# Moving the x0 stores to SyncE's queue and keeping the spectra row by row in long runs

### Which function is being tuned?

```python
x1 = _c1x1(x, conv1_w)                       # 192 -> 48 channels
x_0, x_05, x_1 = (x1[:, :C0], x1[:, C0:C1 - C0], x1[:, C1 - C0:C1])   # 16 each
Fre = _frft2d(x_05.astype(C64), angle)
mag, pha = (jnp.abs(Fre), jnp.angle(Fre))
mag_out = _c1x1(_c3x3(mag * mask1, mag_s_w, mag_s_b) * mask1 + _c1x1(mag * mask2, mag_f_w, mag_f_b) * mask2, mag_w, mag_b)
pha_out = _c1x1(pha, pha_w, pha_b)
Fre_out = jax.lax.complex(mag_out * jnp.cos(pha_out), mag_out * jnp.sin(pha_out))
ifrft = jnp.abs(_frft2d(Fre_out, -angle))
fre = jnp.fft.rfft2(x_1)
fm, fp = (jnp.abs(fre), jnp.angle(fre))
mo = _c1x1(fm, conv_1_w, conv_1_b)
po = _c1x1(fp, conv_1_w, conv_1_b)
x_1o = jnp.fft.irfft2(jax.lax.complex(mo * jnp.cos(po), mo * jnp.sin(po)), s=(H, W))
x_0o = _c1x1(x_0, conv_0_w, conv_0_b)
return _c1x1(jnp.concatenate([x_0o, ifrft, x_1o], axis=1), conv2_w)
# and in reference(): x = x + that, of _gn(x)
```

### What was edited?

Two edits are made together. In forward, the 32 x0 stores of an image leave GpSimd's queue for SyncE's, each pair behind a load of x; GpSimd's stores of magnitude and phase then follow each other with nothing between, and the order of ScalarE (`angle` of the full field before `root` of the half one) and VectorE (`phase(old, 0)` before `magnitude(old, 1)`) is changed with it. Between mix and inverse, the four `spec` tensors become one in which each row of each channel holds the four parts side by side, 386 elements (1544 bytes); mix writes it with 8 stores per image instead of 4, and inverse reads it with 4 loads instead of 32.

```diff
@@ -1020,6 +1020,7 @@
 HF = W // 2 + 1
 FW = [W, HF]
 SPEC = FC * (W + HF)
+WF = W + HF
 AT = [0, FC * W]
 RB = 8
 RR = H // RB
@@ -1118,6 +1119,13 @@
             for dst, src in CONSTS:
                 sp.dma_start(dst, src).then_inc(f_const, 16)
 
+            def store_x0(b, i):
+                sp.wait_ge(x_moved, b * NCH + i + 1)
+                for g in range(2):
+                    dst = pick(cat0, b)[:, R * i:R * i + R, :].rearrange("c (h r g) w -> c h r g w", h=2, r=2)[:, :, :, g, :]
+                    sp.dma_start(dst, s[64 * g:64 * g + FC, i % 2, :, :].rearrange("c h (r w) -> c h r w", r=2)).then_inc(
+                        s_out[i % 2], 16)
+
             def body(b, before):
                 for i in range(NCH):
                     at_least(sp, x_done, b * NCH + i + 1 - XS)
@@ -1125,8 +1133,17 @@
                     sp.dma_start(xA[:, i % XS, :], src[0:CA]).then_inc(f_x[i % XS], 16)
                     for h in range(2):
                         sp.dma_start(xB[CB * h:CB * h + CB, i % XS, :], src[CA:C, 4 * h:4 * h + 4]).then_inc(f_x[i % XS], 16)
+                    if i + 1 < XS:
+                        if before is not None:
+                            store_x0(before, NCH + i + 1 - XS)
+                    else:
+                        store_x0(b, i + 1 - XS)
 
             by_image(sp, B, body)
+            for i in range(NCH + 1 - XS, NCH):
+                store_x0(B - 1, i)
+            for n in range(2):
+                sp.wait_ge(s_out[n], 32 * B * (NCH // 2))
 
         @block.gpsimd
         def _(pool):
@@ -1139,24 +1156,11 @@
                     v = t[q * RR:(q + 1) * RR, FIELD[k]].rearrange("r (c w) -> r c w", c=FC)
                     pool.dma_start(d[q].rearrange("c r w -> r c w"), v).then_inc(out[k], 16)
 
-            def store_x0(b, i):
-                pool.wait_ge(x_moved, b * NCH + i + 1)
-                apart(pool, f_passed)
-                for g in range(2):
-                    dst = pick(cat0, b)[:, R * i:R * i + R, :].rearrange("c (h r g) w -> c h r g w", h=2, r=2)[:, :, :, g, :]
-                    pool.dma_start(dst, s[64 * g:64 * g + FC, i % 2, :, :].rearrange("c h (r w) -> c h r w", r=2)).then_inc(
-                        s_out[i % 2], 16)
-
             def body(b, turned, old):
-                for i in range(NCH):
-                    if b is not None:
-                        store_x0(b, i)
-                    if old is not None and i == 5:
-                        store_polar(old, 1, mg, 8, mag, mag_out)
-                    if old is not None and i == 8:
-                        store_polar(old, 0, ph, PV, pha, pha_out)
-                    if old is not None and i == 12:
-                        store_polar(old, 1, ph, PV, pha, pha_out)
+                if old is not None:
+                    store_polar(old, 0, ph, PV, pha, pha_out)
+                    store_polar(old, 1, mg, 8, mag, mag_out)
+                    store_polar(old, 1, ph, PV, pha, pha_out)
                 if turned is not None:
                     store_polar(turned, 0, mg, 8, mag, mag_out)
 
@@ -1164,7 +1168,6 @@
             for k in range(2):
                 pool.wait_ge(mag_out[k], 16 * RB * B)
                 pool.wait_ge(pha_out[k], 16 * RB * B)
-                pool.wait_ge(s_out[k], 32 * B * (NCH // 2))
 
         @block.tensor
         def _(pe):
@@ -1344,9 +1347,9 @@
                     if turned is not None:
                         move_row(turned, i)
                     if old is not None and i == 1:
+                        angle(old, 0)
+                    if old is not None and i == 2:
                         root(old, 1)
-                    if old is not None and i == 3:
-                        angle(old, 0)
                     if turned is not None and i == 7:
                         squares(turned, 0)
                     if turned is not None and i == 8:
@@ -1406,8 +1409,8 @@
             def body(b, turned, old):
                 if old is not None:
                     signs(old, 1)
+                    phase(old, 0)
                     magnitude(old, 1)
-                    phase(old, 0)
                     ratio(old, 1)
                 if turned is not None:
                     signs(turned, 0)
@@ -1443,7 +1446,7 @@
     v, u, r = sb("v", [128, SPEC]), sb("u", [128, SPEC]), sb("r", [128, SPEC])
     sn, cs = sb("sn", [128, SPEC]), sb("cs", [128, SPEC])
     ta, tw = sb("ta", [128, 2, 4, W]), sb("tw", [128, 2, 4, WIN])
-    out = sb("mixed", [128, 2, SPEC])
+    out = sb("mixed", [128, RR, 2, WF])
 
     def bank(name):
         return ctx.enter_context(nc.psum_tensor(name, [128, 512], F32))
@@ -1500,13 +1503,12 @@
 
             def body(b, before):
                 pool.wait_ge(parts, (b + 1) * PARTS)
-                for part in range(2):
-                    for k in range(2):
-                        pool.dma_start(pick(spec[k][part], b).rearrange("q c r w -> (q c) (r w)"),
-                                       out[:, part, AT[k]:AT[k] + RR * FW[k]]).then_inc(spec_out, 16)
+                for q in range(RB):
+                    pool.dma_start(pick(spec, b)[q].rearrange("r c w -> c r w"),
+                                   out[q * FC:(q + 1) * FC].rearrange("c r a w -> c r (a w)")).then_inc(spec_out, 16)
 
             by_image(pool, B, body)
-            pool.wait_ge(spec_out, 64 * B)
+            pool.wait_ge(spec_out, 16 * RB * B)
 
         @block.tensor
         def _(pe):
@@ -1617,12 +1619,13 @@
                     if j == 0 and k == 0:
                         dve.wait_ge(trig, (b + 1) * TRIG)
 
-                        at_least(dve, spec_out, 64 * b)
+                        at_least(dve, spec_out, 16 * RB * b)
                     c = slice(AT[k] + j * PIECE[k], AT[k] + (j + 1) * PIECE[k])
+                    rows = lambda t: t.rearrange("p (r w) -> p r w", r=4)
                     for part, t in enumerate((cs, sn)):
-                        dve.scalar_tensor_tensor(out=out[:, part, c], in0=pM[j % 2][:, 0:PIECE[k]],
-                                                 scalar=bs[:, 2:3] if k == 0 else bs[:, 4:5], in1=t[:, c], op0=ALU.add,
-                                                 op1=ALU.mult).then_inc(parts, 1)
+                        dve.scalar_tensor_tensor(out=out[:, 4 * j:4 * j + 4, part, k * W:k * W + FW[k]],
+                                                 in0=rows(pM[j % 2][:, 0:PIECE[k]]), scalar=bs[:, 2:3] if k == 0 else bs[:, 4:5],
+                                                 in1=rows(t[:, c]), op0=ALU.add, op1=ALU.mult).then_inc(parts, 1)
 
                 combine(0)
                 for j in range(4):
@@ -1659,7 +1662,7 @@
     fr = sb("ifr", [128, 2, 2 * W])
     dr = sb("idr", [128, 2, 2 * H])
     dc = sb("idc", [HF, 2, W])
-    Y = [sb("Y0", [128, 2, FC, W]), sb("Y1", [128, 2, FC, HF])]
+    Y = sb("Y", [128, FC, 2, WF])
     Q = [sb("Q0", [128, FC, 2, H]), sb("Q1", [HF, FC, 2, H])]
     s2 = sb("s2", [128, 2, FC, W])
     m, t = sb("im", [128, FC * W]), sb("it", [128, FC * W])
@@ -1708,11 +1711,9 @@
             def load_spectra(b):
 
                 at_least(sp, a_done, b * NA)
-                for k in range(2):
-                    for part in range(2):
-                        src = pick(spec[k][part], b)
-                        for q in range(RB):
-                            sp.dma_start(Y[k][q * RR:(q + 1) * RR, part], src[q].rearrange("c r w -> r c w")).then_inc(y_in, 16)
+                src = pick(spec, b).rearrange("q r c w -> (q r) c w")
+                for c in range(0, FC, 4):
+                    sp.dma_start(Y[:, c:c + 4].rearrange("p c a w -> p c (a w)"), src[:, c:c + 4, :]).then_inc(y_in, 16)
 
             def load_slot(b, i):
                 s = i % SL
@@ -1807,12 +1808,12 @@
                 k, c = n // 8, 2 * (n % 8)
                 mat = (fr, dr)[k]
                 if n == 0:
-                    pe.wait_ge(y_in, 16 * 4 * RB * (b + 1))
+                    pe.wait_ge(y_in, 16 * 4 * (b + 1))
                 at_least(pe, a_moved, b * NA + n - 1)
                 for e in range(2):
                     dst = pA[n % 2][0:FW[k], e * 2 * H:(e + 1) * 2 * H]
                     for part in range(2):
-                        mm = pe.matmul(dst, Y[k][:, part, c + e, :], mat[:, part, :], start=(part == 0),
+                        mm = pe.matmul(dst, Y[:, c + e, part, k * W:k * W + FW[k]], mat[:, part, :], start=(part == 0),
                                        stop=(part == 1), skip_group_check=True)
                 mm.then_inc(a_done, 1)
 
@@ -2037,7 +2038,7 @@
     cat0, cat = scratch("cat0", [B, FC, H, W]), scratch("cat", [B, 2 * FC, H, W])
     mag = [scratch(f"mag{k}", [B, RB, FC, RR, FW[k]]) for k in range(2)]
     pha = [scratch(f"pha{k}", [B, RB, FC, RR, FW[k]]) for k in range(2)]
-    spec = [[scratch(f"spec{k}{part}", [B, RB, FC, RR, FW[k]]) for part in range(2)] for k in range(2)]
+    spec = scratch("spec", [B, RB, RR, FC, 2 * WF])
     with ExitStack() as ctx:
```

### What does the profiler show before the change?

How to read it: one execution, slowest core, us unless ns; L and a number is a source line. 1 busy time by engine, 2 the same in 40 slices (tenths; PEclk the granted TensorE clock), 3 DMA queues, 4 the chain that set the end, 5 groups by cost and what they waited for, 6 DMA issues and landing times. The chain is left out here.

```text
span 8252.6 us, 131467 instructions
## 1 busy us (share of the span) xinstructions
PE 7305.1 (89%) x47606; PEld 4424.3 (54%) x47606; DVE 6970.4 (84%) x6662; ACT 3492.4 (42%) x5674; POOL 633.8 (8%) x1118
## 2 busy tenths in 40 slices
PE   5888999999999999999999999999978864977777
PEld 3555555555555555555555555555644432454544
DVE  7998999999899989999998999999527787734444
ACT  3444444444444444444444444444246552221110
POOL 0000000000000000000000000000013331001111
PEclk9999999999999999999999999999988887988888
DMA  4121322233222222222322231222366654579998
GB/s 114 53 56 45 98 76 82 76 90 90 65 82 88 86 76 85 80 73 88 90 80 72 84 90 58 74 71 63 118 187 176 175 123 122 143 169 282 281 292 298
DMA packets 526914, 938.95 MB, mean 114 GB/s; under 512 B 125021, under 2 KB 308750, under 8 KB 506510
## 3 DMA queue, kind: packets, MB, share of 16 engines
q1 hardware_dynamic: 450702, 666.33, 29.1%
q0 software_dynamic: 74112, 264.57, 10.3%
q10 hardware_dynamic: 1536, 0.53, 0.0%
HBM read 586.87 MB, written 277.09 MB: 105 GB/s over the span
## 5 line engine op out<-in xcount | busy, mean ns | idle before, releaser
L781 DVE SCALAR_TENSOR_TENSOR dwo<-y,wdw,dwo 128x1016 f32<-128x1016 f32 (+1 forms) x4096 | 4902.9, 1270 | 94.0 <-ACT dwo L574 94.0
L312 PE MATMUL py<-xA,wqA 128*128 128x512 f32 (+1 forms) x2720 | 1280.3, 593 | 67.4 <-ACT yn L602 27.2
L367 PEld LDWEIGHTS pV<-band,yv 128*128 128x128 f32 x9216 | 1207.7, 191 | 184.5 <-issue 134.0
L367 PE MATMUL pV<-band,yv 128*128 128x192 f32 (+2 forms) x9216 | 1241.5, 294 | 29.3 <-ACT vT L606 27.1
L564 ACT ACTIVATE y<-py 128x512 f32<-128x512 f32 (+1 forms) x1088 | 565.1, 570 | 1032.4 <-PE py L318 1032.4
L318 PE MATMUL py<-xB,wqB 64*128 64x512 f32 (+2 forms) x2720 | 759.2, 620 | 0.0
L312 PEld LDWEIGHTS py<-xA,wqA 128*128 128x128 f32 x2720 | 466.1, 193 | 499.2 <-issue 396.9
L340 PE MATMUL pS<-dwo 64*128 64x128 f32 x8192 | 579.3, 296 | 171.6 <-DVE dwo L781 171.6
L656 ACT ACTIVATE sq<-dwo 128x1024 f32<-128x1024 f32 x512 | 540.1, 1055 | 364.8 <-DVE dwo L781 190.0
L340 PEld LDWEIGHTS pS<-dwo 64*128 64x128 f32 x8192 | 531.0, 205 | 298.4 <-DVE dwo L781 261.7
L574 ACT ACTIVATE dwo<-y,wdw 128x1024 f32<-128x1024 f32 x512 | 558.9, 1145 | 0.0
(11 more groups left out here) (213 smaller groups left out, 7713.1 us busy)
## 6 DMA issues: line engine op xcount, KB each, us to landing
rA<-x_in SPq DMA_DIRECT2D x138, 512.0 KB, 4.5
x<-rA SPq DMA_DIRECT2D x128, 512.0 KB, 2.9
fxA<-x SPq DMA_DIRECT2D x128, 512.0 KB, 4.0
pxA<-x SPq DMA_DIRECT2D x64, 1024.0 KB, 8.8
out<-pxA POOLq DMA_DIRECT2D x64, 1024.0 KB, 6.9
yv<-yn SPq DMA_DIRECT2D x2016, 32.0 KB, 1.9
xA<-x_in SPq DMA_DIRECT2D x112, 512.0 KB, 4.0
sA<-x_in POOLq DMA_DIRECT2D x112, 512.0 KB, 4.1
```

The costliest lines, as they stand in the source:

```text
L312: pe.matmul(py[m][:, 0:k * W], wqA[:, t * 128:t * 128 + 128], xA[s][:, (r0 - first) * W:(r0 - first + k) * W], start=True, stop=False)
L367: mm = pe.matmul(pV[:, at:at + part.stop - part.start], block[:, dw:dw + W], band[:, n, dw, part], start=(c == 0 and dw == 0 and part.stop ...
L781: dve.scalar_tensor_tensor(out=out, in0=y[:, t, dh:dh + R, lo + dw - 1:hi + dw - 1], scalar=wdw[:, t, 3 * dh + dw:3 * dh + dw + 1], in1=ou ...
```

### How fast was the old version?

| | |
|---|---|
| median of 3 runs | 8261.41 us |
| profiled execution | 8254.19 us, span 8252.6 us |
| forward, 6400 to 6500 us | PE busy 81.55 us, DVE 79.57, ACT 60.52, POOL 41.09; granted clock 0.88; DMA share 0.67, 179 GB/s |
| mix, 7000 to 7100 us | PE 88.93, DVE 77.63, POOL 4.23; DMA share 0.67, 158 GB/s |
| inverse, 7500 to 7600 us | PE 76.90, DVE 47.79; clock 0.88; DMA share 0.96, 280 GB/s |
| inverse, 8100 to 8200 us | PE 74.15, DVE 57.42; clock 0.86; DMA share 0.96, 332 GB/s |

### What was predicted before the run?

The prediction took waits on transfers, not arithmetic, to bound inverse and forward. From 8261 us it took 120 for inverse and 64 for forward and added 3 for mix: about 8080 us, range 7990 to 8170.

### Faster or slower?

The kernel now needs 1.5% less time.

The changed kernel takes 8146.3 us (median of 4 runs, 8135.16 to 8151.74); the kernel before, beside it, 8265.06 us. The ratio is 0.9854, 95% interval 0.9838 to 0.987: 1.5% faster, about 119 us.

What follows compares the result with a forecast made beforehand.

Steps and rivals of the forecast that it cites:

- The burst of 32 loads holds SyncE's queue for 31 to 35 us: Inverse: loads of slots 6 and 7 wait behind the `Y` loads; hold falls to about 11 us, they come some 20 us earlier.
- 15 us per image in inverse, 120 us in all: Inverse: of TensorE's 22 us wait for `ct` per image, 15 us go, over 8 images, the first, exposed load included.
- 8 us per image in forward, 64 us in all: Forward: store waits cost TensorE's path 13.5 us per image; unmixing the stores saves 8 us each, 64 us in all.
- both waits: Forward, four images: ScalarE's 54.0 us for the x0 store to free `f_s`, VectorE's 38.5 us for the phase store; both should shrink.
- the next bound: Forward: once the waits shrink, VectorE, 80 us busy of 100, bounds the image.
- Mix loses nothing to 10 us: Mix: bound by VectorE and TensorE; stores shorten to 1544-byte runs but have most of an image to land; 0 to 10 us lost.
- The way to a slower kernel: SyncE's waits delay forward's x loads, short stores cost mix over 10 us per image, other traffic bounds inverse; about 8300 us, chance 0.04.

### Why was the prediction right in direction and mechanism, and too large in size?

The main cause: loading an image's spectra by 4 DMAs with 512 runs of 6176 bytes, in place of 32 DMAs with 8192 runs of 512 and 260 bytes, shortened the inverse stage from 959.8 to 885.2 us, by 74.6 us; the two traces differ by 102 us in all. With the new layout alone the kernel took 8176.17 us, 0.9906 of the time before. Forward became 38.7 us shorter, as the x0 stores left GpSimd's queue; mix and the unchanged part ahead of forward were 11 us longer.

- **The burst of 32 loads holds SyncE's queue for 31 to 35 us, and slots 6 and 7, the last two eighths of an image's loads for the final projection, stand behind it.** Right, though over six images the hold was 27 to 35 us. The burst fell to 1.9 us. The forecast had 11, as if the queue were held until the bytes have moved, and it took the runs for 1544 bytes; with 6176-byte runs the queue is free long before the data land, 15.4 us after the issue. Slot 6 then still waits for an output store, so it loads 6.7 us after the burst began, in place of 30.7: 24 us earlier, against some 20 in the forecast. TensorE's wait for `ct` in its matmuls fell over the whole of inverse from 168.2 to 99.4 us. When SyncE waited for the spectra to land, with nothing else changed, slot 6 loaded 23.3 us after the burst began, and inverse was 20 to 27 us longer.
- **What the prediction left out: time of the DMA engines.** It spoke of runs only through the hold. The engines spent 894 us on inverse before and 788 us after, for the same 265.7 MB. With 4 loads of short runs they spent 845 us and the stage took 922.5 us; with 32 loads of long runs 828 and 918.3 us. Run length and number of issues are worth about half of the gain each. Two kernels held slot 6 equally long, 23.3 and 23.6 us, one with long runs and one with short ones: inverse took 905.4 and 922.5 us, with 794 and 845 us of engines' time. So the packets cost by themselves, about 17 us, though traces of the same inverse code differ by up to 13. A hold about 17 us longer than in the changed kernel cost 20 to 27 us; the kernel before had one 24 us longer, for which that makes an estimated 29 to 39 of its 75 us (20 and 27 us, scaled by the hold). That the rest comes from the engines' time is argued from its rise along with it, and why 32 loads of long runs cost more of it than 4 stays open.
- **15 us per image in inverse, 120 us in all.** This term was too large: 74.6 us were measured, 9.3 per image. The first load, that nothing hides, was counted in and gave nothing: TensorE waited 40.1 us for it before and 42.8 us after, ahead of its first matmul of inverse. And part of the freed time came back as other waits. SyncE's queue waited 246.9 us for output stores to land (`out<-pxB`) over inverse, 143.9 before, and 277.8 us for `cat`, 246.1 before: slots 6 and 7 can't load before stores have emptied their buffers. The stores themselves, 1 MB each, landed in 9.1 us instead of 6.9. The DMA engines were still 0.89 busy.
- **8 us per image in forward, 64 us in all.** Right in kind, too large: 38.7 us. Before, GpSimd issued the x0 stores in one line with eight stores of a field. This is its timeline in the kernel before, and after it ScalarE's:

```profile
6332.07 4.69 POOL L1140 DMA_DIRECT2D pha<-phs  x8 [0.37 <-issue]
6336.75 1.15 POOL L1147 DMA_DIRECT2D cat<-f_s  x2
```

```profile
6335.23 0.69 ACT L1282 ACTIVATE f_s<-fpX,f_fb 128x512 f32<-128x512 f32 x1 [1.39 <-DMA cat<-f_s]
...
6344.97 0.69 ACT L1282 ACTIVATE f_s<-fpX,f_fb 128x512 f32<-128x512 f32 x1 [8.06 <-DMA cat<-f_s]
```

  A pair of x0 stores waits behind 4.69 us of issues, and ScalarE idles 8.06 us for its buffer; the rest of that wait is the store's own time, as stores issued there took 6.7 us (median) to land. SyncE's queue has no such block, and with the x0 stores there but the old order of ScalarE, VectorE and GpSimd kept, forward still took 842.9 us: the queue did it. The DMA engines' time over the first seven images stayed, 420 and 417 us. The Trainium skill, in "DMA: Bandwidth & Descriptors", section "Issuing engines are not separate DMA queues", says that starting DMAs from several engines saves only the sequencers' time to issue, since the same 16 engines run them. This trace agrees in so far as 4.69 us of issue time stood ahead of the stores, and they landed in 2.9 us afterwards against 3.3 before (medians).
- **Where the other 25 us of forward stayed.** The prediction took both waits as nearly gone. Over the first seven images ScalarE's wait for the stores fell only from 89.1 to 67.5 us, and a new one came: TensorE waited 77 us for loads of x (43.0 ahead of weight loads, 34.1 ahead of matmuls), 1 us before. SyncE had run ahead and waited for TensorE to free the buffers of x (378.5 us); now it waits for ScalarE (`f_s`, 214.6 us) ahead of each load, and the loads come late. With four `f_s` buffers instead of two, which takes the store wait away, forward took 823.4 us, 12 to 22 us less: that wait was real and half served. The remainder is not tied to one wait. With the old order of the work kept, the two waits were only 30.0 and 25.9 us, and forward was no shorter (842.9 us), as TensorE waited longer for ScalarE instead. VectorE, where the prediction saw the next bound, was 82.3 us busy of 100 and 86.1 with four buffers.
- **Mix loses nothing to 10 us.** Right: 5 us longer (4.5 to 9 in the five traces with 4 long loads), with the spectra landing in 11.9 us instead of 5.8 and 6.6.
- **The way to a slower kernel** (loads of x held up by SyncE's waits, mix held up by short stores, inverse bound by other traffic) was there in its first part, with TensorE's 77 us of waits for x, but forward gained more by the queue than it lost by them.

So the forecast of 8080 us lay 66 us below the 8146 us measured, towards the upper end of its range; by stage, in the traces, inverse gave 45 us less than forecast and forward 25 us less.

### What carries over to other kernels?

Read a burst of DMA issues twice: by the time it holds its queue and by the time its packets take of the shared engines; a load laid out anew so that each partition's share of a load is one run, and an image four issues, takes off both. Before pricing such a gain, look for the wait that stands next on the same queue (here output stores that free the slots), and count only what it lets through. When a store moves to a queue that also prefetches, its wait moves too: give its buffer more depth, or the prefetch pays for it.

### What did the runs show of the hardware?

- Four issues can hold SyncE's queue for 22.85 us: with 2048 runs of 512 or 260 bytes in each. Four issues of 128 runs of 6176 bytes hold it 1.9 us, 32 issues of 16 such runs 16 us (0.5 us each), and 32 issues of 256 short runs 27 to 35 us. Both the number of runs and the number of issues count.
- Pieces that lie side by side at both ends of a load go as one run: four channels of 1544 bytes made one packet of 6176, and inverse had no packet between 512 bytes and 2 KB.
- The engines' time for the same bytes depends on the runs: 111,696 packets instead of 57,936 over inverse cost 845 instead of 788 us (794 where slot 6 was held equally long), about 1 ns of all 16 engines, 15 to 17 ns of one, per packet more. The Trainium skill, in "DMA: Bandwidth & Descriptors", section "Specifications", puts the smallest transfer at line rate at 512 bytes. Half of these short runs have 512 bytes and half 260, and no run here took them apart, so the trace neither confirms nor denies that figure; it shows that 6176-byte runs were cheaper than the mixture.
- The same x0 stores made fewer packets on GpSimd's queue than on SyncE's: with the 224 stores of the first seven images its queue lost 7168 packets (32 a store) and SyncE's gained 17,979 (about 80 a store).
- More issues of the same long runs cost the engines time as well: 828 instead of 788 us with 32 loads per image, although only 3137 packets were added, 16 for each of the 196 more issues.
